# One more unit picked by one-hot matmuls, and a wait for landing after every four gathered blocks

## What was changed

Fields 17 and 24 join the picked ones, so three units are picked, all ahead of the first duo, and POOL gathers units 3 to 19. POOL now waits for the landing of its last block after every fourth block, up to unit 15, instead of after each unit. The wait of PE for the identity moves from ahead of everything to the first transpose, and its load goes ahead of the ids of units 1 and 2. The weights have six slots instead of eight, and the one-hot buffer shares its memory with `x_quad`, which is written later.

```diff
-W_SLOTS = 8
+W_SLOTS = 6
+GATHERS_AT_ONCE = 4
-HOT_FIELDS = [2, 3, 4, 12]
+HOT_FIELDS = [2, 3, 4, 12, 17, 24]
     def transposed_at(self, u):
+        if u < HOT_UNITS:
+            return 0
...
-        hot = sb("hot", [LANES, HOT_SLOTS, 2, BATCH])
+        hot = x_quad[0:LANES, 2 * (QUADS - HOT_SLOTS):2 * QUADS, :]
...
             for u in range(HOT_UNITS):
                 sp.dma_start(hot_ids_sb[:, u, :, :],
                              hot_ids[u:u + 1, :, :].broadcast_to([LANES, 2, BATCH])).then_inc(hot_ids_loaded[u], 16)
-            sp.dma_start(ident[:, :], identity).then_inc(ident_loaded, 16)
+                if u == 0:
+                    sp.dma_start(ident[:, :], identity).then_inc(ident_loaded, 16)
...
-                if part == 0 and u > HOT_UNITS:
-
-                    before = (u - 1 - HOT_UNITS) // GATHER_SLOTS + 1
-                    pool.wait_ge(unit_gathered[(u - 1) % GATHER_SLOTS], 16 * 2 * CHUNKS * before)
+                done = g - 2 * CHUNKS * HOT_UNITS
+                if 0 < done < 2 * CHUNKS * (PAIRED + 4 - HOT_UNITS) and done % GATHERS_AT_ONCE == 0:
+
+                    last, landed = divmod(g - 1, 2 * CHUNKS)
+                    before = (last - HOT_UNITS) // GATHER_SLOTS
+                    pool.wait_ge(unit_gathered[last % GATHER_SLOTS], 16 * (2 * CHUNKS * before + landed + 1))
...
             def transpose_unit(u):
                 turn = (u - HOT_UNITS) // GATHER_SLOTS + 1
+                if u == HOT_UNITS:
+                    pe.wait_ge(ident_loaded, 16)
                 pe.wait_ge(unit_gathered[u % GATHER_SLOTS], 16 * 2 * CHUNKS * turn)
...
-            pe.wait_ge(ident_loaded, 16)
             for r in range(len(plan.rounds)):
```

More of the change, by code:

```diff
@@ L335, in _ @@
                         dve.wait_ge(hot_used, n - HOT_SLOTS + 1)
-                    nc.vector.tensor_scalar(hot[:, n % HOT_SLOTS, :, :], hot_ids_sb[:, u, :, :],
+                    nc.vector.tensor_scalar(hot[:, 2 * (n % HOT_SLOTS):2 * (n % HOT_SLOTS) + 2, :], hot_ids_sb[:, u, :, :],
                                             lane_rows_sb[:, q:q + 1], None, ALU.is_equal).then_inc(hot_ready, 1)
@@ L377, in pick_unit @@
                                                 hot_tables[:, u, s, q * DIM:(q + 1) * DIM],
-                                                hot[:, n % HOT_SLOTS, s, :], start=q == 0, stop=q == per_lane - 1)
+                                                hot[:, 2 * (n % HOT_SLOTS) + s, :], start=q == 0, stop=q == per_lane - 1)
                     last.then_inc(hot_used, 1)
```

## What the kernel has to compute

```
e = jnp.stack([tbl_0[ids[:, 0]], tbl_1[ids[:, 1]], ...], axis=1)   # (512, 40, 64)
i_idx, j_idx = np.triu_indices(40, k=1)                            # 780 pairs
viW = jnp.einsum('bpd,pde->bpe', e[:, i_idx, :], W)                # W: (780, 64, 64)
z = jnp.einsum('bpe,bpe->bp', viW, e[:, j_idx, :])
h = jnp.concatenate([z, dense_ctx], axis=1)                        # dense_ctx: (512, 16)
h = jnp.maximum(h @ W_top1 + b_top1, 0.0)
h = jnp.maximum(h @ W_top2 + b_top2, 0.0)
y = h @ W_top3
```

## The kernel as it stood

| what | value |
|---|---|
| median of 3 runs | 363.11 us |
| profiled execution, its own time | 365.85 us |
| its span on the core | 364.0 us |
| mean granted TensorE clock | 0.977 |
| PE busy | 327.0 us (90%) |
| DVE busy | 244.2 us (67%) |
| POOL busy | 227.0 us (62%) |
| ACT busy | 41.5 us (11%) |
| DMA | 22.76 MB, mean 63 GB/s |

### One profiled run, no edit

The page is one execution under the profiler, slowest core; times in us unless marked ns, Lnnn a source line. Parts: engine busy times, 40 slices in busy tenths (PEclk is TensorE's granted clock), DMA queues, the critical chain, the costliest instruction groups (busy, mean ns, idle before and its releaser), DMA issues.

```text
span 364.0 us, 4047 instructions
## 1 busy us (share of the span) xinstructions
PE 327.0 (90%) x1660; PEld 117.7 (32%) x1660; DVE 244.2 (67%) x217; ACT 41.5 (11%) x67; POOL 227.0 (62%) x186
## 2 busy tenths in 40 slices
PE   0099787699999998499999999999999999999997
PEld 0023332233333342133333333333333333323442
DVE  0265945368788876168868989889989999990000
ACT  0100100000010003120042000600033000000032
POOL 5373666667666556667228287777899599993000
PEclk9999969899999999879999999999999999999999
DMA  5425312132323822223111222122212200000000
GB/s 144 140 78 184 77 27 60 43 82 54 80 52 82 310 78 52 50 54 80 45 59 46 70 67 65 45 73 72 67 44 58 59 0 2 0 0 2 0 0 0
DMA packets 13634, 22.76 MB, mean 63 GB/s; under 512 B 3505, under 2 KB 3889, under 8 KB 13488
## 3 DMA queue, kind: packets, MB, share of 16 engines
q1 hardware_dynamic: 7750, 14.28, 13.2%
q0 software_dynamic: 4608, 4.73, 6.8%
q10 hardware_dynamic: 1258, 3.49, 2.7%
HBM read 22.49 MB, written 0.00 MB: 62 GB/s over the span
## 4 chain that ended last, share of the span: by engine, by line
PE 57%; POOL 25%; issue 13%; DMA 4%; ACT 0%; POOLq 0%
PE y_ps L409 34%; POOL gathered L248 25%; PE z_ps L430 13%; PE y_ps L440 5%; DMA gathered<-in_tbl,ids_sb 4%; PE y_ps L476 2%; PE t_ps L440 2%; PE t_ps L388 1%; DMA ids_sb<-ids_rows 1%; PE y_ps L482 1%; ACT zT L302 0%; ACT y_row L324 0%; POOLq L247 0%
## 5 line engine op out<-in xcount | busy, mean ns | idle before, releaser
L409 PE MATMUL y_ps<-x,w 64*128 64x512 f32 x800 | 193.1, 621 | 0.1
L248 POOL DMA_INDIRECT gathered<-in_tbl,ids_sb x144 | 138.1, 959 | 80.0 <-DMA gathered<-in_tbl,ids_sb 40.0
L359 DVE TENSOR_TENSOR prod<-y_ps,x_quad 128x1024 f32<-128x1024 f32 x120 | 138.4, 1216 | 17.4 <-PE y_ps L409 14.8
L359 DVE TENSOR_TENSOR prod<-y_ps,x 128x1024 f32<-128x1024 f32 x80 | 93.1, 1217 | 45.2 <-PE y_ps L409 37.5
L409 PEld LDWEIGHTS y_ps<-x,w 64*128 64x128 f32 x800 | 74.6, 192 | 106.8 <-issue 79.8
L268 POOL TENSOR_TENSOR prod<-prod 128x1024 f32<-128x1024 f32 x38 | 88.6, 2368 | 23.6 <-DVE prod L359 23.5
L430 PE MATMUL z_ps<-prod,select 128*32 128x512 f32 x648 | 79.9, 600 | 0.7 <-ACT zT L302 0.7
L430 PEld LDWEIGHTS z_ps<-prod,select 128*32 128x32 f32 x648 | 15.9, 108 | 57.8 <-issue 36.7
L288 ACT COPY x<-t_ps 128x512 f32<-128x512 f32 x20 | 11.7, 585 | 186.7 <-PE t_ps L388 168.0
L376 PE MATMUL t_ps<-hot,hot_tables 125*64 125x512 f32 x64 | 16.2, 663 | 18.6 <-DMA ident<-identity 17.9
L388 PE MATMUL t_ps<-ident,gathered 128*128 128x128 f32 x72 | 12.8, 304 | 15.4 <-DMA gathered<-in_tbl,ids_sb 15.4
(11 more groups left out here) (13 smaller groups left out, 11.6 us busy)
## 6 DMA issues: line engine op xcount, KB each, us to landing
w<-w_rows SPq DMA_DIRECT2D x50, 256.0 KB, 2.8
gathered<-in_tbl,ids_sb POOLq DMA_INDIRECT x144, 2.5
w<-w_rows ACTq DMA_DIRECT2D x1, 1792.0 KB, 8.7
hot_ids_sb<-hot_ids SPq DMA_DIRECT2D x2, 500.0 KB
hot_tables<-in_tbl ACTq DMA_DIRECT2D x4, 250.0 KB
w<-w_rows ACTq DMA_DIRECT2D x1, 512.0 KB, 10.3
ids_sb<-ids_rows SPq DMA_DIRECT2D x1, 80.0 KB, 1.9
ident<-identity SPq DMA_DIRECT2D x1, 64.0 KB, 15.9
```

Of the source, the lines that this page charges most:

```text
L248: nc.gpsimd.indirect_dma_start(gathered[:, slot, c, s * DIM:(s + 1) * DIM], None, tables[f][:, :], bass.IndirectOffsetOnAxis(ap=ids_sb[:, ...
L359: nc.vector.tensor_tensor(prod[:, d % PROD_SLOTS, :, :], y_ps[:, d % DUO_SLOTS, :, :], factor, ALU.mult).then_inc(prod_ready, 1)
L409: last = nc.tensor.matmul(y_ps[:, d % DUO_SLOTS, half, :], w[rows, r % W_SLOTS, d % ROUND, :], x[rows, u, :], start=True, stop=True)
```

## Forecast, written ahead of the run

POOL's gathers and their landing bind the kernel up to 152.2 us; ten more waits (+15 us), eight gathers fewer (-10) and start loads (+1) put unit 13 and the end 6 us later: 369 us, range 362 to 373.

## Timing with the edit

Change in run time: +4.4%.

The changed kernel takes 378.88 us (median of 10 runs, 376.76 to 380.98) against 363.21 us of the kernel before (10 runs, 361.58 to 364.39): ratio 1.0435, 95% interval 1.0404 to 1.0466, so 15.7 us slower. The profiled execution took 379.17 us with a span of 376.9 us; the one of before took 365.85 us, 2.6 us more than the median of its kernel, so the two traces differ by 13.3 us, and that is what they can explain of the 15.7 us.

What follows compares the result with a forecast made beforehand.

Steps and rivals of the forecast that it cites:

- The end goes by unit 13's landing: On PE: the end moves with unit 13's landing, near 158 us instead of 152.2, so the end comes 6 us later.
- The eight gathers that fall away: On POOL: unit 2 is no longer gathered, which saves 8 gathers at 1.25 us, 10 us, and its wait.
- The number of extra waits: On POOL ahead of unit 13's last block: 21 waits for landing instead of 11, ten more.
- the price of the extra waits: On POOL: ten more waits for landing at about 1.5 us each cost 15 us.
- 1 us more for the loads at the start: At the start: a table pair and ids more to load, up to four waits there, weights in a shorter burst; 1 us.
- The later waits: On POOL: an undisturbed wait idles about 1.8 us where two plain gathers have 0.30, costing about 1.5 us.
- The early waits: On POOL in the first 35 us: a wait costs 4 to 5 us; up to four instead of two fall there.
- the way to a faster time: Early waits hide in loads that must drain anyway; unit 4 lands soon after 31 us, end near 360; faster 0.17.
- A side step: On PE at the start: a wash, the first pick sooner, the third pick added, the duos at about 36 us.
- The first pick: On PE: without the 17.9 us wait for the identity it begins at about 11 to 12 us, some 6 sooner.
- PE's gains and losses in that stage: On PE ahead of unit 13: what it gains or loses is mostly swallowed by its waits.

## Looking back

### Why the prediction was right in direction and too small in size

It was wrong: the kernel is 15.7 us slower, where 6 us were forecast (369 us, range 362 to 373), and 378.88 us lies above the range.

**The main cause.** POOL waits for a landing after every four gathered blocks instead of after every eight, and its gathers set when unit 13 is there, which sets the end. Up to that point POOL stood idle in such waits for 55.1 us in 21 waits, against 29.5 us in 11 before. Put back alone to eight, the kernel took 357.2 us instead of 378.9; with the wait after every four and only two units picked it took 388.1 us, and with the wait after every two 417.6 us (one run). In all of these, and before the change, the span behind the transpose of unit 13 was 210 to 212 us.

**What held.** The end goes by unit 13's landing: it moved by 13.3 us, and the profiled execution's time by 379.17 - 365.85 = 13.3 us. The remaining 2.4 us of the measured 15.7 are not in the traces: the profiled execution of the kernel before was itself 2.6 us above its median, and why is open. The eight gathers that fall away were to give 10 us; in the run with the waits put back, where the sum of the waits was that of before (29.4 and 29.5 us), unit 13 came 8.9 us sooner. The number of extra waits was right too: 21 instead of 11.

**The step that failed: the price of the extra waits.** The forecast took 1.5 us net for each of the ten, 15 us, and 1 us more for the loads at the start. They cost 55.1 - 29.5 - 10 x 0.30 = 22.6 us, 2.26 us each (the sums of POOL's waits up to unit 13, after and before, less the plain step of 0.30 us that each wait replaces). Of the 15.7 - 6 = 9.7 us by which the forecast fell short, this is 22.6 - 16 = 6.6 us; 0.7 us are a later start and longer gathers, and 2.4 us are the part outside the traces. The 6.6 us have two parts.

- The later waits. I took the 1.8 us idle of an undisturbed wait. But before the change the 9 waits after 40 us already held 19.5 us, 2.17 us each, since two of them (2.50 and 4.50 us) met other loads; after the change the 18 hold 39.6 us, 2.20 each. Nine more cost 39.6 - 19.5 - 9 x 0.30 = 17.4 us where 9 x 1.5 = 13.5 us had been taken: 3.9 us more. With the weights of the later 44 rounds left unloaded, the 18 waits fell to 35.6 us and the kernel from 378.9 to 374.9 us.
- The early waits. Three of 5.17, 4.74 and 5.66 us stand in place of two of 4.68 and 5.33: 5.6 us more for one wait, 5.3 net, where 1.5 us and the extra 1 us had been taken: 2.8 us more. The forecast itself had read that a wait in this stretch costs 4 to 5 us and that more of them would fall into it, but it did not carry this price into its sum. That the early waits might hide in loads that must drain anyway, the way to a faster time, did not come about: POOL stood still about 5 us in each of the three, and it could go on behind unit 4 only at 41.97 us, where that way had unit 4 there soon after 31. With two units picked and a wait after every four gathers the third early wait was 2.88 us and not 5.66. So about 2.8 us of the early loss came with the third pick; that its larger loads are the reason is likely, but no run separates them from the moment at which the wait came.

The mean over all waits of the kernel before, 29.5 us / 11 = 2.68, net 2.38 us, would have come closer: ten at that price less 10 us are +13.8 us, against 13.3 measured. That this fits so well is in part luck. The mean holds three long waits of 4.5 to 5.3 us among 11, and the long ones did not double: with 21 waits there were four, with 43 waits five, and with 23 waits and two picks three. The others were 1.87 us in the mean before, 2.03 after the change and 1.95 with a wait after every two gathers. At the mean price the step from every four to every two would have cost 51 us net; it cost 39.3.

**A side step that was also off, and cost nothing.** The first pick was to start at 11 to 12 us, once PE no longer waited for the identity. It started at 16.6 us, held by the tables to be picked from, whose load ended there, and the duos began at 41.7 us, where the forecast had about 36, as before; before they had begun at 34.7. PE then still stood idle for 7.55 and 4.55 us ahead of units 12 and 13, so those 7 us were swallowed, as the forecast had said of PE's gains and losses in that stage. That the run with one wait for eight gathers, with the same late start, took only 357.2 us shows it as well.

**What the rest of the change is worth.** With the waits put back, three picks, the earlier identity, six weight slots, the shared buffer and no waits for landing from unit 16 on take 357.2 us against 363.0 us of the kernel before, timed beside it: 5.8 us less (ratio 0.985, 0.9806 to 0.9895). Unit 13 is then transposed at 143.3 us, 8.9 us sooner than before. Which share of the 5.8 us each of these has was not tried apart at this number of waits; together they are a gain, so they don't explain the loss. With a wait after every four gathers the third pick alone is worth 9.2 us (388.1 us without it, 378.9 with it).

### What to carry to other kernels

Where an engine issues transfers and waits for their landing, count its waits on the path to the point that sets the end, and price an added wait between two values of the trace: the shortest kind was too low here (1.5 us net), and the mean of all waits, the long ones among them, too high (2.38 us net). A wait more or less cost POOL 2.26 us net from the kernel before to the changed one, 2.04 with one wait for eight gathers put back, 1.83 with two picks (against the kernel before) and 1.79 from every four to every two. Price apart the waits that will fall beside a large load: they were about 5 us each, and among 11, 21 and 43 waits only three, four and five were of that kind. A wait for landing did not get cheaper for having fewer gathers ahead of it, so halving the group nearly doubled the sum: 29.4, 55.1 and 101.0 us for one wait after eight, four and two gathers. A change that bundles a gain (8 gathers less, with all else 5.8 us) and a loss (ten more waits, 21.6 us) is best told apart by putting one constant back.

### What the runs showed of the hardware

- A gathered group's wait for landing was longer where the DMA engines moved much else. With the weights' stream left out, POOL's idle time ahead of the next gather was 1.67 to 1.85 us in 16 of the 18 later waits. Beside the stream, 256 KB a round, eight of the 18 were 2.05 to 2.66 us, while the others but one stayed at 1.68 to 1.89. Beside the tower's weights (1,792 KB and 512 KB) the last one was 5.13 us, with the DMA engines busy for 0.97 of the stretch from 127.2 to 132.3 us. At the start, beside the first loads, at least two waits of 4.6 to 5.8 us stood in every run.
- The wait did not get shorter for fewer gathers ahead of it: after eight, four and two gathers the shortest later ones up to unit 13 were 1.74, 1.68 and 1.67 us with three picks. The Trainium skill, page "DMA: Bandwidth & Descriptors", section "Anatomy of one DMA — SWDGE (gpsimd) path", gives a fixed cost of about 2.0 us for one DMA issued from GpSimd, mostly the wait for its completion, whatever its size. Here a gather took 2.5 us in the median from issue to landing, which is near it; no run varied the size of a gather.
- After the idle time ahead of units 12 and 13 (7.55 and 4.55 us) the four matmuls of a transpose took 1.12 us instead of 0.66, and the mean granted clock of 140 to 180 us was 0.83, between its two levels (1.2 and 2.4 GHz). Before the change the transpose of unit 13 took 1.11 us as well, after 5.14 us idle, and the 40 us from that transpose on had a clock of 0.92 before and 0.93 after, so this was no part of the difference.
